# Moving the local projections, transposes and value products to later steps of a hand-written tile order

## The chip, the cores and the metric

The kernel runs on one core of one Trainium2 chip. The metric is the device time of one launch in microseconds, the median of several runs. All times here are microseconds unless a row says ns.

## What is computed

The input is 32 sequences of 512 tokens with 256 features, all in fp32. Each sequence goes through two blocks.

- An attention block with 16 heads of 16 dimensions, whose four projections carry a rank-8 LoRA term, then `x = layernorm(x + attention(x))`.
- A block with a light and a heavy branch. The light branch is a layernorm, a qkv projection to 8 heads of 64 dimensions, attention inside windows of 64 tokens over the window before, the own one and the one behind, and an output projection. The heavy branch picks tokens by an iterative balancing of scores (50 rounds of a logsumexp) and runs full attention over them. Then `x = layernorm(x + heavy + light)`.

The light branch's attention is all that the change moves:

```
q, k, v = split(layernorm(x) @ Wqkv.T)          # 512 x 512 each
sim  = einsum(q, expand(k)) * SCALE             # a window against three windows
attn = softmax(where(valid, sim, -1e9))
o    = einsum(attn, expand(v))                  # then o @ Wout.T
```

## The kernel before, in words

The program has two parts. The first does everything but the heavy branch and takes some four fifths of the time; the second (`run_heavy`) does the heavy branch and the last layernorm. The change touches the first only.

The first part is a software pipeline over the sequences, written out by hand. A phase works on several sequences at once: it loads and projects one ("load"), takes the row maxima of the scores of the next ("next"), does the softmax attention of the current one ("cur"), and runs the rest of the one before ("prev"): normalization, output projection, layernorm, and the whole local attention. The "tail" piece projects the local attention's result of the sequence before that. 31 phases have both "cur" and "prev"; one more has "prev" alone and the balancing rounds on ScalarE and VectorE.

A phase has 16 x 4 slots. In what follows a slot is numbered 4m + k, from 0 to 63. Every engine has its own in-order queue, and each walks through the same slots and waits on semaphores.

- In every even slot TensorE does two score products of the current and two of the next sequence (L937 and L950). ScalarE takes the first pair with one exp over 128 x 1024 (L584), VectorE takes the second with one row maximum over 128 x 1024 (L695). L937 of a slot waits for the exp of the even slot before, L950 for the maximum of the even slot before: each pair has two PSUM banks and no second set.
- In every slot with k = 1 TensorE does `values` (L804), the product of the probabilities and v.
- Between these, `tiles_of` (line 60) says which other products a slot holds. Each such tile goes into one of three PSUM banks in turn (`bank`, line 376). A tile waits until the tile three places before it in this sequence has been copied out (line 811); `TAKEN_BY` (line 52) says whether ScalarE or VectorE copies it.

The tiles of the local attention are these. `lp 0` to `lp 11` are the projections (L205 to L207; lp 0 to 7 give q and k, lp 8 to 11 give v). `S n` are local scores (L874, L879, L886), always issued in pairs into two banks; VectorE takes their maxima (L703 to L706), ScalarE their exps (L563). The even S of a pair has its exps in the slot where it is issued, the odd one two slots later. After four S tiles VectorE takes reciprocals (L757), and GpSimd multiplies the probabilities by them (L531, L534). `T n` are transposes of the probabilities, of four 128 x 128 pieces for even n and three for odd n (L901). VectorE copies the even ones (L747), ScalarE the odd ones (L624). `O n` is the product with v of four transposed tiles T 4n to T 4n + 3 (L912, 20 matmul passes); ScalarE copies it (L626). `mx n` transposes the row maxima of the next sequence (L815), and VectorE copies it (L667, L668).

From slot 26 on there are four cycles of eight slots, p = 0 to 3, and a rest, p = 4, from slot 58. A place in a cycle is called a step, 0 to 7. Step 0 and step 4 hold the S pairs of the cycle. The T tiles of a cycle belong to the S tiles of the cycle before, so cycle 0 has none and holds the lp tiles 9, 8, 11 and 10 in their place. Slots 33 and 49, the last steps of cycles 0 and 2, end with an mx tile, as do slots 17 and 63.

Of the kernel before, what the change touches and what calls it, by code (L numbers as in the profile page):

```python
# [11 lines left out]
ACT = mybir.ActivationFunctionType  # L12
# [6 lines left out]
T = S // P  # L19
# [13 lines left out]
LP_ORDER = (0, 4, 1, 5, 2, 6, 3, 7, 8, 9, 10, 11)  # L33
# [15 lines left out]
BY_ACT, BY_DVE = 0, 1  # L49
# [5 lines left out]
    "lp": lambda name: int(name.split()[1]) % 2, "S": lambda name: BY_ACT, "T": lambda name: 1 - int(name.split()[1]) % 2,  # L55
    "O": lambda name: BY_ACT, "lz": lambda name: BY_DVE,
}


def tiles_of(m, k, has):  # L60

    names = []
    at_ = 4 * m + k
    if "tail" in has and at_ in (1, 2):
        names.append(f"lz {at_ - 1}")
    if "prev" in has:
        if m == 0:
            names.append(f"tok {k}")
        names += {5: ["aT 0"], 6: ["aT 1"], 8: ["y 0", "y 1"], 14: ["xl 0"], 15: ["xl 1"], 20: ["rt"], 63: ["O 3"]}.get(at_, [])
        if 17 <= at_ < 25:  # L70
            names.append(f"lp {LP_ORDER[at_ - 17]}")
        p, step = divmod(at_ - 26, 8)
        if 0 <= p < 4:
            if step in (0, 4):
                names += [f"S {4 * p + step // 2}", f"S {4 * p + step // 2 + 1}"]
            if step in (1, 3, 5, 6):
                n = (1, 3, 5, 6).index(step)
                names.append(f"T {4 * p - 4 + n}" if p else f"lp {(9, 8, 11, 10)[n]}")
            if step == 7 and p:
                names.append(f"O {p - 1}")  # L80
        if p == 4 and step < 4:
            names.append(f"T {12 + step}")
    if "load" in has:
# [51 lines left out]
def block_kernel(nc, x, xT, wq, wk, wv, wo, aq, ak, av, ao, bq_, bk_, bv_, bo_,  # L135
# [3 lines left out]
    with ctx:  # L139
# [132 lines left out]
        with ExitStack() as c1:  # L272
# [27 lines left out]
            alT = qkl[:, 0:M2, :]  # L300
# [54 lines left out]
            def run(phases):  # L355
# [30 lines left out]
                with nc.Block() as block:  # L386
# [150 lines left out]
                    def _(act):  # L537
                        for f, (p, par, has) in enumerate(phases):
# [38 lines left out]
                            for m in range(16):  # L577
                                for k in range(4):
# [10 lines left out]
                                    for name in tiles_of(m, k, has):  # L589
# [30 lines left out]
                                        elif kind == "T":  # L620
# [3 lines left out]
                                            ins = nc.scalar.activation(pTl[:, at_:at_ + 3 * P], b[:, 0:3 * P], ACT.Copy)  # L624
                                        elif kind == "O":
                                            ins = nc.scalar.activation(alT[:, n, :], b, ACT.Copy)  # L626
                                        ins.then_inc(c_act, 1)
# [22 lines left out]
                    def _(dve):  # L650
# [7 lines left out]
                        for f, (p, par, has) in enumerate(phases):  # L658
# [30 lines left out]
                            for m in range(16):  # L689
                                for k in range(4):  # L690
# [5 lines left out]
                                    for name in tiles_of(m, k, has):  # L696
# [44 lines left out]
                                        elif kind == "lp":  # L741
                                            ins = nc.vector.tensor_copy(vl[:, n - 2 * M2, :], b)
                                        elif kind == "T":
                                            if n == 0 and "load" in has:
# [749 lines left out]
```

## Time and profile before

| | us |
|---|---|
| median of 3 runs (4892.91 to 4896.12) | 4893.03 |
| profiled execution | 4882.3 |
| its span | 4880.6 |
| TensorE busy in the span | 4339.8 (89%) |
| VectorE busy | 3103.3 (64%) |
| ScalarE busy | 2532.9 (52%) |
| GpSimd busy | 1289.9 (26%) |

The profiled execution's own time is 1.7 us over its span and 10.7 us under the median of the runs. Busy time counts instructions in flight; the ends of matmuls are modelled, and a matmul's record is longer than the distance to the next one, so a TensorE that is 89% busy is not at 89% of its peak. How far it is held up is read from the waits and from the distances between starts.

### The profile page before, as it was taken

The numbers are of one execution on the slowest core, as the hardware profiler recorded it, in microseconds if no ns is written. First come the engines' busy times: TensorE is split into PE (matmuls) and PEld (weight loads), VectorE is DVE, ScalarE is ACT, GpSimd is POOL, SyncE is SP. The second block draws the span as 40 slices with busy tenths as digits, with TensorE's granted clock in tenths as the row PEclk, the third lists the DMA queues.
The fourth block names the chain that finished last, engine by engine and source line by source line (L and its number), as shares of the span: only waits on it lengthen the run. The fifth ranks groups of instructions, "written<-read, shape, count | busy, mean of one in ns | idle before, by whom it ended". The sixth has DMA issues, their size and how long they took to land. (4 is left out here: it accounts for less than half of the span.)

```text
span 4880.6 us, 76833 instructions
## 1 busy us (share of the span) xinstructions
PE 4339.8 (89%) x27192; PEld 2672.7 (55%) x27192; DVE 3103.3 (64%) x6175; ACT 2532.9 (52%) x5407; POOL 1289.9 (26%) x1367
## 2 busy tenths in 40 slices
PE   3799999999999999999999999999998529999998
PEld 1355555555555555555555555555554318888887
DVE  3566666666666666666666666666663466766665
ACT  0355555555555555555555555555566524444443
POOL 1022222222222222222222222222222114344433
PEclk8899999999999999999999999999999759999998
DMA  3222222121222212122211222211110011222221
GB/s 108 75 64 70 72 62 66 62 62 62 69 67 66 65 62 62 62 65 74 62 62 62 68 70 68 66 62 62 59 39 14 15 38 64 65 73 76 73 65 61
DMA packets 192662, 307.38 MB, mean 63 GB/s; under 512 B 40416, under 2 KB 80288, under 8 KB 192288
## 3 DMA queue, kind: packets, MB, share of 16 engines
q1 hardware_dynamic: 192288, 302.48, 19.8%
q8 instruction: 225, 3.69, 0.3%
q14 instruction: 149, 1.22, 0.1%
HBM read 182.52 MB, written 117.70 MB: 62 GB/s over the span
## 5 line engine op out<-in xcount | busy, mean ns | idle before, releaser
L695 DVE TENSOR_REDUCE nmax<-PS 128x2 f32<-128x1024 f32 x1024 | 1252.3, 1223 | 705.8 <-PE PS L950 705.4
L584 ACT ACTIVATE probs<-PS 128x1024 f32<-128x1024 f32 x1024 | 1048.0, 1023 | 565.8 <-PE PS L937 562.3
L531 POOL TENSOR_TENSOR pl_own<-pl_own,recl 128x768 f32<-128x768 f32 x192 | 281.5, 1466 | 1183.2 <-DVE recl L757 1183.2
L937 PE MATMUL PS<-qs,ks 50*128 50x512 f32 x2048 | 517.5, 502 | 28.8 <-ACT probs L584 25.8
L804 PE MATMUL PS<-probs,vx 128*17 128x512 f32 x4096 | 540.8, 600 | 0.0
L950 PE MATMUL PS<-ks,qs 48*128 48x512 f32 x2048 | 441.7, 426 | 65.2 <-DVE nmax L695 47.0
L563 ACT ACTIVATE pl_own<-PS,nml 128x256 f32<-128x256 f32 (+1 forms) x768 | 337.1, 450 | 111.0 <-DVE nml L706 64.5
L937 PEld LDWEIGHTS PS<-qs,ks 50*128 50x128 f32 x2048 | 192.4, 185 | 362.8 <-issue 255.5
L912 PE MATMUL PS<-qk,vl 128*64 128x256 f32 (+3 forms) x2560 | 229.0, 325 | 95.7 <-ACT qk L624 95.4
L912 PEld LDWEIGHTS PS<-qk,vl 128*64 128x64 f32 x2560 | 190.5, 139 | 216.8 <-ACT qk L624 192.3
L205 PE MATMUL PS<-xlT,wl 128*128 128x512 f32 x512 | 224.7, 439 | 68.1 <-DVE xlT L763 68.1
L1249 ACT ACTIVATE ph<-PS,nmh 128x257 f32<-128x257 f32 x256 | 118.3, 475 | 313.9 <-DVE nmh L1280 313.9
L901 PE MATMUL PS<-ident,pl_own 128*128 128x128 f32 x1344 | 234.1, 292 | 47.1 <-ACT xn L563 32.5
L950 PEld LDWEIGHTS PS<-ks,qs 48*128 48x128 f32 x2048 | 199.2, 190 | 128.8 <-DVE nmax L695 88.1
L901 PEld LDWEIGHTS PS<-ident,pl_own 128*128 128x128 f32 x1344 | 141.9, 142 | 214.5 <-ACT xn L563 113.6
L506 POOL TENSOR_TENSOR xn<-xn,b_o 128x1024 f32<-128x1024 f32 x32 | 75.6, 2364 | 629.1 <-DMA xn<-in_x_dram 629.1
L531 POOL TENSOR_TENSOR xn<-xn,recl 128x768 f32<-128x768 f32 x64 | 93.8, 1466 | 548.6 <-DVE recl L757 548.6
L920 PE MATMUL PS<-wlo,qkl 128*128 128x256 f32 x1024 | 236.5, 384 | 0.9 <-ACT qkl L626 0.9
L616 ACT ACTIVATE qkl<-PS 128x512 f32<-128x512 f32 x128 | 76.6, 598 | 264.1 <-PE PS L207 263.9
L879 PE MATMUL PS<-qkl 64*128 64x256 f32 x1536 | 211.7, 381 | 0.0
L920 PEld LDWEIGHTS PS<-wlo,qkl 128*128 128x128 f32 x1024 | 190.9, 191 | 35.6 <-DVE x L750 10.8
L207 PE MATMUL PS<-xlT,wl 128*128 128x512 f32 x512 | 206.2, 403 | 0.0
(232 smaller groups left out, 8977.0 us busy)
## 6 DMA issues: line engine op xcount, KB each, us to landing
parts_d<-parts SPq DMA_DIRECT2D x256, 256.0 KB, 2.0
qs<-parts_d SPq DMA_DIRECT2D x768, 64.0 KB, 2.2
ks<-parts_d SPq DMA_DIRECT2D x768, 64.0 KB, 2.2
xT_s<-in_xT_dram SPq DMA_DIRECT2D x32, 512.0 KB, 3.7
xn<-in_x_dram SPq DMA_DIRECT2D x32, 512.0 KB, 3.8
norm_d<-xn SPq DMA_DIRECT2D x32, 512.0 KB, 2.6
light_d<-x SPq DMA_DIRECT2D x32, 512.0 KB, 3.2
norm<-norm_d SPq DMA_DIRECT2D x32, 512.0 KB, 4.9
```

The costliest lines, as they stand in the source:

```text
L205: nc.tensor.matmul(out_, a(LO), b(HI), start=start, stop=False)
L531: nc.gpsimd.tensor_tensor(wide, wide, recl[:, h, 0:3].rearrange("p (j a) -> p j a", a=1) .broadcast_to([P, 3, 2 * P]), ALU.mult).then_inc( ...
L563: ins = nc.scalar.activation(to[:, 2 * P * j:2 * P * j + wide], b[:, 2 * P * (j % 2):2 * P * (j % 2) + wide], ACT.Exp, bias=nml[:, h, j:j ...
L584: nc.scalar.activation(probs[:, 2 * (n % 3):2 * (n % 3) + 2, :], PS[:, 2:4, :], ACT.Exp).then_inc(s_p, 1)
L695: nc.vector.reduce_max(top[:, u // 2 % 4, u % 2, :], PS[:, 0:2, :], AX.X, negate=True).then_inc(s_max, 1)
L804: ins = nc.tensor.matmul(PS[32 * r:32 * r + W1, PV_BANK, :], vx[par][:, t, 4 * hg + r, :], probs[:, 2 * ((32 * curs + 2 * m + r // 2) % 3) ...
L879: ins = nc.tensor.matmul(into[r][:, at_], q[r][:, j * P - WIN:j * P + WIN], k[r][:, (j - 1) * P:(j + 1) * P], start=False, stop=True, skip ...
L901: ins = nc.tensor.transpose(b[:, at_ * P:(at_ + 1) * P], piece, ident[:, :])
L912: ins = nc.tensor.matmul(b[D2 * r:D2 * r + D2, first:last], vl[:, kb, D2 * (2 * n + r):D2 * (2 * n + r + 1)], pTl[:, from_:from_ + last - ...
L920: ins = nc.tensor.matmul(b[:, E * (t % 2):E * (t % 2) + E], alT[:, m, t * P:(t + 1) * P], wlo[:, m, :], start=m == 0, stop=m == M2 - 1)
L937: ins = nc.tensor.matmul(PS[:, 2 + a, :], ks[par][rows, slot, t * P:(t + 1) * P], qs[par][rows, slot, :], start=True, stop=True)
L950: ins = nc.tensor.matmul(PS[:, a, :], qs[1 - par][rows, slot, t * P:(t + 1) * P], ks[1 - par][rows, slot, :], start=True, stop=True)
```

## The change

Four things change in the table of slots, and one in who copies.

- The eight projections lp 0 to lp 7 move one slot later, from slots 17 to 24 to slots 18 to 25.
- The four T tiles of a cycle move from steps 1, 3, 5, 6 to steps 2, 3, 5, 7. In cycle 0 the projections lp 9, 8, 11, 10 move the same way.
- O 0, O 1 and O 2 move from step 7 of cycles 1, 2 and 3 to step 1 of cycles 2 and 3 and, for O 2, to step 0 of the rest p = 4, ahead of T 12. O 3 stays in slot 63.
- The O tiles are copied by VectorE in place of ScalarE.

```
--- before.py
+++ after.py
@@ -53,7 +53,7 @@
     "mx": lambda name: BY_DVE, "tok": lambda name: BY_DVE, "aT": lambda name: BY_ACT, "y": lambda name: BY_DVE,
     "qk": lambda name: BY_ACT, "v": lambda name: BY_DVE, "rt": lambda name: BY_ACT, "xl": lambda name: BY_ACT,
     "lp": lambda name: int(name.split()[1]) % 2, "S": lambda name: BY_ACT, "T": lambda name: 1 - int(name.split()[1]) % 2,
-    "O": lambda name: BY_ACT, "lz": lambda name: BY_DVE,
+    "O": lambda name: BY_DVE, "lz": lambda name: BY_DVE,
 }
 
 
@@ -67,19 +67,19 @@
         if m == 0:
             names.append(f"tok {k}")
         names += {5: ["aT 0"], 6: ["aT 1"], 8: ["y 0", "y 1"], 14: ["xl 0"], 15: ["xl 1"], 20: ["rt"], 63: ["O 3"]}.get(at_, [])
-        if 17 <= at_ < 25:
-            names.append(f"lp {LP_ORDER[at_ - 17]}")
+        if 18 <= at_ < 26:
+            names.append(f"lp {LP_ORDER[at_ - 18]}")
         p, step = divmod(at_ - 26, 8)
         if 0 <= p < 4:
             if step in (0, 4):
                 names += [f"S {4 * p + step // 2}", f"S {4 * p + step // 2 + 1}"]
-            if step in (1, 3, 5, 6):
-                n = (1, 3, 5, 6).index(step)
+            if step == 1 and p > 1:
+                names.append(f"O {p - 2}")
+            if step in (2, 3, 5, 7):
+                n = (2, 3, 5, 7).index(step)
                 names.append(f"T {4 * p - 4 + n}" if p else f"lp {(9, 8, 11, 10)[n]}")
-            if step == 7 and p:
-                names.append(f"O {p - 1}")
         if p == 4 and step < 4:
-            names.append(f"T {12 + step}")
+            names += (["O 2"] if step == 0 else []) + [f"T {12 + step}"]
     if "load" in has:
         for n, place in enumerate(((1, 0), (1, 3), (2, 1), (2, 2))):
             if (m, k) == place:
@@ -622,8 +622,6 @@
                                                 act.wait_ge(s_split, 8 * (loads + 1))
                                             at_ = 2 * HALF * (n % 4 // 2) + 4 * P
                                             ins = nc.scalar.activation(pTl[:, at_:at_ + 3 * P], b[:, 0:3 * P], ACT.Copy)
-                                        elif kind == "O":
-                                            ins = nc.scalar.activation(alT[:, n, :], b, ACT.Copy)
                                         ins.then_inc(c_act, 1)
                                     if "prev" in has and (m, k) == (3, 0):
 
@@ -740,6 +738,8 @@
                                             ins = nc.vector.tensor_scalar(qkl[:, n, :], b, D2 ** -0.5 if n < M2 else 1.0, None, ALU.mult)
                                         elif kind == "lp":
                                             ins = nc.vector.tensor_copy(vl[:, n - 2 * M2, :], b)
+                                        elif kind == "O":
+                                            ins = nc.vector.tensor_copy(alT[:, n, :], b)
                                         elif kind == "T":
                                             if n == 0 and "load" in has:
                                                 dve.wait_ge(s_split, 8 * (loads + 1))
```

TensorE's queue at the end of cycle 2 of a phase (slots 48 and 49) and the start of cycle 3, with what each row waits for. s_p counts the exps of L584, s_max the maxima of L695, c_act and c_dve the copies of ScalarE and VectorE. Before:

```order
L901 MATMUL PS<-ident,pl_own 128x128 [waits s_lnorm,c_act]
L901 MATMUL PS<-ident,pl_own 128x128 x2
L804 MATMUL PS<-probs,vx 17x512 [waits s_p]
L804 MATMUL PS<-probs,vx 17x512 x3
L912 MATMUL PS<-qk,vl 64x192 [waits c_dve,c_act]
L912 MATMUL PS<-qk,vl 64x192
L912 MATMUL PS<-qk,vl 64x256 x4
L912 MATMUL PS<-qk,vl 64x128 x2
L912 MATMUL PS<-qk,vl 64x64 x2
L815 MATMUL PS<-ident,nmax 16x128 [waits s_max,c_dve]
L937 MATMUL PS<-qs,ks 128x512 [waits s_p]
```

The same place now:

```order
L804 MATMUL PS<-probs,vx 17x512 [waits s_p]
L804 MATMUL PS<-probs,vx 17x512 x3
L901 MATMUL PS<-ident,pl_own 128x128 [waits s_lnorm,c_act]
L901 MATMUL PS<-ident,pl_own 128x128 x2
L815 MATMUL PS<-ident,nmax 16x128 [waits s_max,c_act]
L937 MATMUL PS<-qs,ks 128x512 [waits s_p]
L937 MATMUL PS<-qs,ks 128x512
L950 MATMUL PS<-ks,qs 128x512 [waits s_max]
L950 MATMUL PS<-ks,qs 128x512
L874 MATMUL PS<-far,halves 128x512 [waits c_dve,c_act]
L874 MATMUL PS<-far,halves 128x512
L879 MATMUL PS<-qkl 128x256 x4
```

T 7 (L901 x3 in all) has moved behind `values`, O 1 (L912) has left the slot and stands behind the S pair of the next cycle, and mx 2 (L815), which waited for a copy of VectorE, now waits for one of ScalarE.

TensorE's queue in slots 17 and 18 of a phase, where the first projection waits for the low part of the normalized input (s_xlo). Before:

```order
L804 MATMUL PS<-probs,vx 17x512 [waits s_p]
L804 MATMUL PS<-probs,vx 17x512 x3
L205 MATMUL PS<-xlT,wl 128x512 [waits s_xlo,c_act]
L206 MATMUL PS<-xlT,wl 128x512
L207 MATMUL PS<-xlT,wl 128x512
L205 MATMUL PS<-xlT,wl 128x512
L206 MATMUL PS<-xlT,wl 128x512
L207 MATMUL PS<-xlT,wl 128x512
L815 MATMUL PS<-ident,nmax 16x128 [waits s_max,c_act]
L937 MATMUL PS<-qs,ks 128x512 [waits s_p]
```

The same place now:

```order
L804 MATMUL PS<-probs,vx 17x512 [waits s_p]
L804 MATMUL PS<-probs,vx 17x512 x3
L815 MATMUL PS<-ident,nmax 16x128 [waits s_max,c_act]
L937 MATMUL PS<-qs,ks 128x512 [waits s_p]
L937 MATMUL PS<-qs,ks 128x512
L950 MATMUL PS<-ks,qs 128x512 [waits s_max]
L950 MATMUL PS<-ks,qs 128x512
L205 MATMUL PS<-xlT,wl 128x512 [waits s_xlo,c_act]
L206 MATMUL PS<-xlT,wl 128x512
```

mx 0 and the score products of slot 18 now stand ahead of the projection lp 0.

## Rows read from the trace of the kernel before

**Rows 1.** Stretches: length, busy PE, PEld, DVE, ACT, POOL, then clock, DMA share, GB/s
```profile
1994.33:2013.62 19.29, 17.03 (x86) 10.10 (x83) 11.81 (x19) 8.55 (x14) 3.33 (x3) 1.00 0.31 112
2013.62:2026.83 13.21, 13.21 (x85) 7.05 (x81) 8.70 (x13) 8.81 (x22) 0.74 (x1) 1.00 0.00 1
2026.83:2039.44 12.61, 10.96 (x91) 5.76 (x90) 8.95 (x15) 8.66 (x23) 5.02 (x7) 1.00 0.34 92
2039.44:2051.83 12.39, 11.17 (x96) 5.87 (x93) 8.39 (x13) 8.77 (x24) 3.55 (x5) 1.00 0.40 101
2051.83:2064.15 12.32, 11.02 (x91) 5.82 (x90) 8.95 (x15) 9.15 (x24) 3.38 (x5) 1.00 0.01 3
2064.15:2072.30 8.15, 8.13 (x66) 4.25 (x63) 5.43 (x7) 5.09 (x7) 1.73 (x2) 1.00 0.00 0
```

**Rows 2.** Waits of TensorE over the span: us in total, times, longest
```profile
PE PS L912 <- ACT qk L624: 95.4, 98, 7.9
PE PS L205 <- DVE xlT L763: 68.1, 32, 2.8
```

**Rows 3.** Timeline, slot 17: start, duration, engine, line; in brackets idle before
```profile
1993.35 1.05 PE L804 MATMUL PS<-probs,vx 128*17 128x512 f32 x8
...
1995.47 1.03 DVE L763 TENSOR_TENSOR xlT<-oT,xlT 128x512 fp32r<-128x512 f32 x1
...
1996.65 0.47 PE L205 MATMUL PS<-xlT,wl 128*128 128x512 f32 x1 [2.26 <-DVE xlT L763]
...
1998.12 0.27 PE L815 MATMUL PS<-ident,nmax 128*16 128x128 f32 x1
```

**Rows 4.** Timeline of cycle 2, from its first score product to mx 2
```profile
2039.44 0.51 PE L937 MATMUL PS<-qs,ks 50*128 50x512 f32 x2
...
2040.03 0.39 PE L874 MATMUL PS<-far,halves 64*128 64x512 bf16 x2
...
2040.23 1.23 DVE L695 TENSOR_REDUCE nmax<-PS 128x2 f32<-128x1024 f32 x1 [3.02 <-PE PS L950]
...
2041.21 0.66 PE L901 MATMUL PS<-ident,xn 128*128 128x128 f32 x4
...
2041.80 0.50 PE L937 MATMUL PS<-qs,ks 50*128 50x512 f32 x2
...
2042.09 0.48 ACT L563 ACTIVATE pl_own<-PS,nml 128x256 f32<-128x256 f32 x1 [1.02 <-DVE nml L706]
...
2042.46 1.05 PE L804 MATMUL PS<-probs,vx 128*17 128x512 f32 x8
...
2042.57 0.68 DVE L747 COPY qk<-PS 128x512 f32<-128x512 f32 x1
...
2043.00 1.02 ACT L584 ACTIVATE probs<-PS 128x1024 f32<-128x1024 f32 x1
...
2043.44 0.55 PE L901 MATMUL PS<-ident,xn 128*128 128x128 f32 x3
...
2044.71 0.22 ACT L563 ACTIVATION_READ_ACCUMULATOR pl_own<-PS,nml 128x1 f32 x1
...
2044.99 0.28 PE L874 MATMUL PS<-far,halves 64*128 64x256 bf16 x2
...
2046.01 0.66 PE L901 MATMUL PS<-ident,pl_own 128*128 128x128 f32 x4
...
2047.76 0.55 PE L901 MATMUL PS<-ident,pl_own 128*128 128x128 f32 x3 [0.43 <-ACT pl_own L563]
...
2049.29 0.51 ACT L624 ACTIVATE qk<-PS 128x384 f32<-128x384 f32 x1
...
2049.95 1.74 PE L912 MATMUL PS<-qk,vl 128*64 128x192 f32 x20 [0.66 <-ACT qk L624]
...
2051.62 0.28 PE L815 MATMUL PS<-ident,nmax 128*16 128x128 f32 x1
2051.72 0.60 ACT L626 ACTIVATE qkl<-PS 128x512 f32<-128x512 f32 x1 [1.92 <-PE PS L912]
```

More of the change, by code:

```diff
@@ L55 @@
     "lp": lambda name: int(name.split()[1]) % 2, "S": lambda name: BY_ACT, "T": lambda name: 1 - int(name.split()[1]) % 2,
-    "O": lambda name: BY_ACT, "lz": lambda name: BY_DVE,
+    "O": lambda name: BY_DVE, "lz": lambda name: BY_DVE,
 }
@@ L69, in tiles_of @@
         names += {5: ["aT 0"], 6: ["aT 1"], 8: ["y 0", "y 1"], 14: ["xl 0"], 15: ["xl 1"], 20: ["rt"], 63: ["O 3"]}.get(at_, [])
-        if 17 <= at_ < 25:
-            names.append(f"lp {LP_ORDER[at_ - 17]}")
+        if 18 <= at_ < 26:
+            names.append(f"lp {LP_ORDER[at_ - 18]}")
         p, step = divmod(at_ - 26, 8)
@@ L75, in tiles_of @@
                 names += [f"S {4 * p + step // 2}", f"S {4 * p + step // 2 + 1}"]
-            if step in (1, 3, 5, 6):
-                n = (1, 3, 5, 6).index(step)
+            if step == 1 and p > 1:
+                names.append(f"O {p - 2}")
+            if step in (2, 3, 5, 7):
+                n = (2, 3, 5, 7).index(step)
                 names.append(f"T {4 * p - 4 + n}" if p else f"lp {(9, 8, 11, 10)[n]}")
-            if step == 7 and p:
-                names.append(f"O {p - 1}")
         if p == 4 and step < 4:
-            names.append(f"T {12 + step}")
+            names += (["O 2"] if step == 0 else []) + [f"T {12 + step}"]
     if "load" in has:
@@ L624, in _ @@
                                             ins = nc.scalar.activation(pTl[:, at_:at_ + 3 * P], b[:, 0:3 * P], ACT.Copy)
-                                        elif kind == "O":
-                                            ins = nc.scalar.activation(alT[:, n, :], b, ACT.Copy)
                                         ins.then_inc(c_act, 1)
@@ L742, in _ @@
                                             ins = nc.vector.tensor_copy(vl[:, n - 2 * M2, :], b)
+                                        elif kind == "O":
+                                            ins = nc.vector.tensor_copy(alT[:, n, :], b)
                                         elif kind == "T":
```

## The prediction

> **What bounds the kernel now.** I read the stretches first, then who waits for whom, then the timeline of one phase. The stretches give the lengths of the parts of a phase that the change touches: slots 17 to 25 take 19.29 us, cycle 0 13.21, cycles 1, 2 and 3 12.61, 12.39 and 12.32, the rest 8.15 [rows 1]. In each TensorE is busy nearly all the time and ScalarE and VectorE two thirds to three quarters of it, at a granted clock of 1.00. So TensorE's queue sets the pace, and what a change of order can give back are its waits. The list of waits names two that the change speaks of: the value product O waits 98 times for ScalarE's copy of the odd T tile (L912 for L624, 95.4 us), and the first projection waits 32 times for the low part of the input (L205 for L763, 68.1 us) [rows 2].
>
> The timeline of cycle 2 shows what else there is [rows 4]. Its own starts give TensorE's work: 0.59 us for a pair of score products (39.44 to 40.03), 1.18 for an early S pair, 0.59 for a T of four pieces, 0.98 for `values` (42.46 to 43.44), 1.03 for a late S pair (44.98 to 46.01), 1.67 for O (49.95 to 51.62). Against them three waits stand out. The late S pair starts at 44.99; without waits it would at 43.44 + 0.48 + 0.58 = 44.50. T 7 starts at 47.76 instead of 46.01 + 0.59 + 0.58 = 47.18, as ScalarE is late with the even S of the pair, whose bank it takes. And O starts at 49.95 instead of 47.76 + 0.48 + 0.98 = 49.22, since the copy of T 7 (L624) ends at 49.80. Together 0.49 + 0.58 + 0.73 = 1.8 us, so the cycle has 10.6 us of work. Cycles 1 and 3 wait 2.2 and 1.9 us by the same sum (12.61 and 12.32 less 10.4, there being no mx tile).
>
> **The projections, slots 17 to 25.** `values` start at 93.35 and need 0.98, so TensorE is free at 94.33; lp 0 starts at 96.65 [rows 3]. The wait of 2.3 us is VectorE's, whose subtraction L763 ends at 96.50, and it stays where it is. But mx 0 (0.20) and the score pair of slot 18 (0.59) now stand ahead of lp 0 and are done inside the wait, and the exp and the maximum of slot 18 start that much earlier. Both find their inputs: the maximum of slot 16 ended at about 94.96. Slot 18's maximum waits in VectorE's queue until the rest of slot 17 is done, about 98.3, ends at 99.5, and slot 20 asks for it at 99.6. Gain 0.79, of which I take 0.73, as the small matmul behind slot 20's scores may come 0.06 early for its input. The last projection falls into slot 25, and slots 26 and 27 keep only scores and the first S pair, 1.77 us: slot 28's L950 must wait for slot 26's maximum (0.79 us from L937 to its start and 1.23 for itself in cycle 2, somewhat more where a copy stands ahead), **0.2 us lost**.
>
> **Cycle 1** loses O (1.67) and keeps 8.8 us of work. ScalarE and VectorE still have four exps (1.02) and four maxima (1.23), four S tiles and the T copies (0.51 and 0.68), so their queues bind at some places. In order of time: step 2's L950 waits 0.2 for step 0's maximum, step 4's scores 0.1 for the exp that stands behind the first S tile, the late S pair 0.3 for the odd S tile's exps (a wait that cycle 2 has now, [rows 4]), the scores of the next cycle 0.35 for step 6's maximum, which follows the copy of T 2. That is 9.8 us.
>
> **Cycle 2** has O 0 at step 1, with T 3's copy two steps back: no wait. Step 2's scores start at 3.46 us after step 0's, their exp runs from 4.0 to 5.0, and the exps of S 9 (0.9, by 43.90 to 44.93 of [rows 4]) end at 5.93. T 5 comes three places behind S 9 in the ring now and is ready at 5.71: **a new wait of 0.26 us**. The step 4 waits are gone, as step 2's exp and maximum had three microseconds. T 7 is ready at 10.3 and its bank at 10.2. mx 2 is ready at 10.76, but three places before it stands S 11, whose exps follow step 6's exp (10.1 to 11.1) and end at 11.97: **a new wait of 1.26 us**. With mx the cycle ends at 12.2.
>
> **Cycle 3** has T 9's wait of 0.26 like T 5's. At its end there is no mx tile, and the scores of slot 58 wait for step 6's exp (11.12) and maximum (11.65), 0.73 in all: 11.5 us. **The rest** has O 2 in addition, 1.70 us. It waits 0.4 for the copy of T 11; T 14 waits 0.2 for GpSimd's multiplication, O 3 0.1 for T 15's copy; before, 0.4 us of waits stood here. That makes 8.15 - 0.4 + 1.7 + 0.7 = 10.2 us.
>
> **The copies of O** go from ScalarE (0.60) to VectorE, where a copy of the same size takes 0.68 [rows 4]. On VectorE the copy of O 0 runs at 3.65 to 4.33, ahead of step 2's maximum, which could start at 4.4: it is covered by TensorE's time for O. Step 0's S maxima end before it, at 3.4. What waits behind it is that maximum and, next, the T copy; if the cover went, 0.68 would fall on each of three O tiles. I count 0. The Trainium skill (Perfetto Trace Analysis, section Optimizing Scalar/DVE Operations) speaks against this edit: an access to PSUM costs about 125 ns on VectorE and 51 ns on ScalarE. By that, an estimate from the page, four copies a phase in 31 phases would add 9 us if all lay on the path; by the rows' 0.08 each it is 10 us, and off the path nothing.
>
> **The sum.** Cycles 1 to 3 and the rest: 12.61 + 12.39 + 12.32 + 8.15 = 45.47 before, 9.8 + 12.2 + 11.5 + 10.2 = 43.7 after, 1.77 less. With 0.73 and -0.20 a phase gets 2.3 us shorter. 31 phases: 71 us. The phase with the balancing rounds runs on the chain between ScalarE and VectorE; there O's copy leaves one side of it for the other, and I count 0 with 5 us either way. The heavy part does not change. Against the profiled execution's 4882.3 us that gives 4811; the median of the runs is 10.7 higher, so 4893 - 71 = **4822 us**. About 0.2%, 10 us, is what a measurement can tell from no change.
>
> **The rivals.**
>
> *The new waits do not come.* T 5, T 9 and mx 2 together are 1.8 us of new waits that I worked out from ScalarE's queue. If ScalarE, rid of O's copy, is always ahead, the gain is 4.1 us a phase, 127 us: 4766 us. For it: ScalarE is 71% busy in cycle 2. Against: the exps of S 11 start only after step 6's exp, which follows S 10, in the order that the cycle has now [rows 4]. Chance 0.07.
>
> *ScalarE is later than I have it.* Each of the three tiles then waits 0.5 us longer, the gain is 0.8 us a phase, 25 us: 4868 us. For it: in cycle 2 the exp of step 2 starts at 43.00, 1.2 us behind its L937, where 0.6 is enough [rows 4]. Chance 0.15.
>
> *VectorE takes the place of ScalarE.* The copy of O stands ahead of a maximum on which the next L950 depends. If three of four lie on the path, 3 x 0.68 = 2.0 us of the 2.3 are gone: 4893 - 9 = 4884 us. For it: the margin in front of step 2's maximum is under 0.1 us. Against: that maximum is not asked for until 2 us after its end. The page named above would put a few microseconds on top. Chance 0.07.
>
> *It gets slower.* The place is the ring of three banks: T 5, T 9 and mx 2 now each stand right behind an odd S tile, the last that ScalarE gets to. If ScalarE is one exp late there (1.02 us), each waits that much longer, 3.06 us a phase against the gain of 2.3: 0.76 lost, 24 us, 4917 us. It decides from 0.77 us of lateness at each of the three. For it: the exp of step 2 is 0.6 us late now, and ScalarE's work in these cycles is 8.7 us of 12.4. Against: with O ahead of step 2, ScalarE is through with the S tile before that exp is due. Chance 0.08.
>
> *The order was not what bound it.* TensorE's starts are so dense that waits only shift: 4893 us. Against: the clock is 1.00 and the waits are seen as gaps in the starts. Chance 0.04.
>
> **How the numbers follow.** My forecast, the sum with waits off by a few tenths, has 0.59: 4790 to 4860 us. With the first two rivals, faster by over 0.2% has 0.59 + 0.07 + 0.15 = 0.81, less 0.01 for their edges: 0.80. Within 0.2%: 0.07 + 0.04 and part of the edges, 0.12. Slower: 0.08. The range of 8 in 10 reaches from 4785, part of the way to the rival with more gain, to 4880, past the later ScalarE.
>
> **What would show it.** Right: L912's wait for L624 falls from 98 times and 95 us to some 40 us, most of it in the balancing phase; lp 0's wait for L763 falls from 2.3 to 1.5 us; cycle 1 takes 9.8 us, the rest 10.2; L815 waits over 1 us for L563 once in a phase, at slot 49; T 5 and T 9 wait 0.3 us for L563. Wrong: L950 waits more for L695 than before behind L626's successor on VectorE, or mx 2, T 5 and T 9 wait over 0.7 us longer each, or a phase from its first to its last slot is not 2 to 3 us shorter.

## The result, and where the profile of after differs

The changed kernel takes 4771.43 us (median of four runs, 4761.33 to 4782.11) against 4892.97 us of before on the same chip. The ratio is 0.9753, with a 95% interval of 0.9732 to 0.9773: 121 us less, where the prediction had 71. The profiled execution took 4765.55 us with a span of 4763.8, so 116.8 us less span than before. The forecast had the direction and most of the mechanism, and its range, 4785 to 4880, missed the result on the fast side.

First the stretches of after, as those of [rows 1]: slot 18 to slot 25, cycle 0 to cycle 3, the rest. Columns: length, busy PE, PEld, DVE, ACT, POOL, then granted clock, DMA share, GB/s. The last row is two microseconds out of another phase.

```profile
1933.68:1952.16 18.48, 17.34 (x86) 10.16 (x82) 11.05 (x18) 8.48 (x14) 3.58 (x3) 1.00 0.32 116
1952.16:1965.36 13.20, 13.20 (x83) 7.16 (x83) 9.19 (x14) 8.13 (x22) 0.67 (x1) 1.00 0.00 1
1965.36:1974.80 9.44, 9.24 (x71) 4.39 (x71) 8.53 (x14) 8.12 (x20) 2.94 (x4) 1.00 0.25 66
1974.80:1986.88 12.08, 10.99 (x94) 5.67 (x93) 9.59 (x16) 9.30 (x27) 3.61 (x4) 1.00 0.49 130
1986.88:1997.75 10.87, 10.60 (x92) 5.50 (x91) 9.14 (x15) 7.92 (x20) 3.60 (x4) 1.00 0.08 22
1997.75:2008.19 10.44, 9.86 (x84) 5.72 (x84) 7.17 (x11) 4.96 (x10) 3.61 (x4) 1.00 0.01 2
...
1151.83:1153.83 2.00, 2.00 (x7) 1.52 (x6) 1.69 (x5) 0.99 (x2) 1.34 (x1) 0.50 0.15 55
```

Cycles 1 to 3 and the rest take 42.83 us instead of 45.47 [rows 1], and cycle 0 is as long as before. The work of O has moved from cycles 1 to 3 into cycles 2, 3 and the rest. The busy TensorE in those four rows is 40.69 of 42.83 us, so about 2 us of gaps are left. Second, the waits of TensorE over the span, as in [rows 2]: total, times, longest.

```profile
PE PS L950 <- DVE nmax L693: 47.7, 86, 2.2
PE PS L205 <- DVE xlT L763: 35.0, 29, 2.8
PE PS L912 <- ACT qk L624: 32.5, 36, 9.1
...
PE PS L815 <- ACT pl_own L563: 25.9, 30, 0.9
```

O's wait for the T copy went from 98 times and 95.4 us to 36 times and 32.5; with it went 63 us. The wait of lp 0 fell from 68.1 to 35.0 us. L950's wait for the maximum stayed (47.0 us, 85 times, in before). New is L815's (mx 2) for the exps L563, 30 times, 0.87 us each.

Third, the timeline of the same phase of after, in order: slots 17 and 18; the beginning of cycle 0; the last maximum of cycle 1 and the first L950 of cycle 2; cycle 2, from slot 44 to mx 2 in slot 49; and the end of cycle 3 with slot 58.

```profile
1932.69 1.05 PE L804 MATMUL PS<-probs,vx 128*17 128x512 f32 x8
...
1933.08 1.22 DVE L693 TENSOR_REDUCE nmax<-PS 128x2 f32<-128x1024 f32 x1
...
1933.68 0.28 PE L815 MATMUL PS<-ident,nmax 128*16 128x128 f32 x1
...
1933.88 0.50 PE L937 MATMUL PS<-qs,ks 50*128 50x512 f32 x2
...
1934.35 0.50 PE L950 MATMUL PS<-ks,qs 48*128 48x512 f32 x2
...
1934.82 1.03 DVE L763 TENSOR_TENSOR xlT<-oT,xlT 128x512 fp32r<-128x512 f32 x1
...
1936.00 0.47 PE L205 MATMUL PS<-xlT,wl 128*128 128x512 f32 x1 [1.14 <-DVE xlT L763]
...
1952.50 0.39 PE L950 MATMUL PS<-ks,qs 48*128 48x512 f32 x2
...
1952.93 1.23 DVE L693 TENSOR_REDUCE nmax<-PS 128x2 f32<-128x1024 f32 x1
...
1954.21 0.51 PE L950 MATMUL PS<-ks,qs 48*128 48x512 f32 x2
...
1973.87 1.22 DVE L693 TENSOR_REDUCE nmax<-PS 128x2 f32<-128x1024 f32 x1
...
1975.14 0.49 PE L950 MATMUL PS<-ks,qs 48*128 48x512 f32 x2
...
1978.52 0.69 DVE L742 COPY qkl<-PS 128x512 f32<-128x512 f32 x1 [0.40 <-PE PS L912]
...
1980.94 0.55 PE L901 MATMUL PS<-ident,xn 128*128 128x128 f32 x3 [0.22 <-ACT pl_own L563]
...
1984.79 1.02 ACT L584 ACTIVATE probs<-PS 128x1024 f32<-128x1024 f32 x1
...
1985.25 0.55 PE L901 MATMUL PS<-ident,pl_own 128*128 128x128 f32 x3
...
1986.39 0.22 ACT L563 ACTIVATION_READ_ACCUMULATOR pl_own<-PS,nml 128x1 f32 x1
...
1986.67 0.28 PE L815 MATMUL PS<-ident,nmax 128*16 128x128 f32 x1 [0.87 <-ACT pl_own L563]
...
1996.67 1.02 ACT L584 ACTIVATE probs<-PS 128x1024 f32<-128x1024 f32 x1
...
1996.88 1.22 DVE L693 TENSOR_REDUCE nmax<-PS 128x2 f32<-128x1024 f32 x1
...
1997.75 0.51 PE L937 MATMUL PS<-qs,ks 50*128 50x512 f32 x2
...
1998.15 0.50 PE L950 MATMUL PS<-ks,qs 48*128 48x512 f32 x2
```

The reader sees the planned order: mx 0 and slot 18's scores stand between `values` (1932.69) and lp 0 (1936.00), and of the wait of 2.26 us [rows 3] 1.14 us are left. L950 starts 0.47 us behind L937 and not 0.34, right behind the end of slot 16's maximum (1934.30); this costs nothing as long as lp 0 can't start yet. T 5 waits 0.22 us and mx 2 waits 0.87, both for exps of an odd S tile (L563), as the prediction had them queued.

One phase is not enough, however. The table takes every phase with "cur" but the first two and the last, cut at the starts of the slots' L937 in the timeline: the median of each part, the mean of the phase, and in how many of 28 phases the granted clock is 0.79 instead of 1.00 over eight microseconds, read from 4.3 us behind slot 16's L937. Slots 16 to 25 stand together, since the change moves work between them.

| us | before | after | projections alone | T and O alone | O copy alone | after, O on ScalarE |
|---|---|---|---|---|---|---|
| slots 0 to 15 | 33.46 | 33.46 | 33.46 | 33.47 | 33.46 | 33.46 |
| slots 16 to 25 | 23.33 | 22.55 | 22.57 | 23.31 | 23.30 | 22.54 |
| cycle 0 | 13.21 | 13.19 | 13.22 | 13.16 | 13.21 | 13.19 |
| cycle 1 | 12.62 | 9.44 | 12.62 | 9.44 | 12.61 | 9.44 |
| cycle 2 | 12.38 | 12.07 | 12.38 | 12.08 | 12.38 | 12.07 |
| cycle 3 | 12.33 | 10.88 | 12.34 | 10.90 | 12.72 | 10.89 |
| rest | 8.15 | 10.44 | 8.14 | 10.45 | 8.15 | 10.44 |
| phase, mean | 115.92 | 112.07 | 114.73 | 113.14 | 116.06 | 112.13 |
| phases at 0.79 | 10 | 2 | 1 | 8 | 5 | 3 |

Each column is one profiled execution. The phase gets 3.85 us shorter, times 31 is 119 us. Of it 2.65 us are in cycles 1 to 3 and the rest, and 0.75 to 0.78 in slots 16 to 25 of an ordinary phase. The remaining 0.4 us is in the last line of the table, which the prediction did not have.

Outside the table, the profiled executions of before, after and five of the experiments reach the second phase with "cur" after 220 to 222 us, and those of the other seven (e1, e2, e6 to e9 and e11) after 229 to 233, at a lower granted clock; whether the edit or the execution brings this about is open.

### What the clock does behind lp 0's wait

Two phases of before, both with the same wait; first those eight microseconds of each (columns as above):

```profile
601.64:609.64 8.00, 5.95 (x20) 4.16 (x21) 5.12 (x12) 2.54 (x4) 3.32 (x3) 0.79 0.51 176
718.57:726.57 8.00, 5.96 (x29) 3.95 (x29) 5.73 (x13) 3.63 (x7) 3.33 (x3) 1.00 0.50 164
```

The same two places in the timeline of before, and two subtractions L763 in different phases with GpSimd's instruction near them:

```profile
603.69 0.77 PE L205 MATMUL PS<-xlT,wl 128*128 128x512 f32 x1 [2.26 <-DVE xlT L763]
604.25 0.63 PE L206 MATMUL PS<-xlT,wl 128*128 128x512 f32 x1
...
715.19 1.27 POOL L500 TENSOR_TENSOR parts<-qk,parts 128x512 fp32r<-128x512 f32 x1 [0.81 <-DMA parts_d<-parts]
...
715.42 1.59 DVE L763 TENSOR_TENSOR xlT<-oT,xlT 128x512 fp32r<-128x512 f32 x1 [0.28 <-ACT xlT L613]
...
720.61 0.47 PE L205 MATMUL PS<-xlT,wl 128*128 128x512 f32 x1 [2.25 <-DVE xlT L763]
720.91 0.40 PE L206 MATMUL PS<-xlT,wl 128*128 128x512 f32 x1
...
2223.89 0.69 DVE L763 TENSOR_TENSOR xlT<-oT,xlT 128x512 fp32r<-128x512 f32 x1 [0.28 <-ACT xlT L613]
...
2226.02 1.28 POOL L500 TENSOR_TENSOR parts<-qk,parts 128x512 fp32r<-128x512 f32 x1 [3.16 <-DMA parts_d<-parts]
```

In the first, TensorE comes out of its wait of 2.26 us with matmuls of 0.63 us, in the second with such of 0.40. The granted clock is 0.79 on the mean in the one and 1.00 in the other; this is called a fall here, and within such a fall a stretch of 2 us shows 0.50 (the last row of after's stretches), the lower of the two levels, 1.2 instead of 2.4 GHz. A phase with a fall has 24.8 us in slots 16 to 25, one without 23.3: 1.5 us each. Before has ten of them in 28 phases, after two. That is 8 x 1.5 / 28 = 0.43 us a phase, 13 us in all. The rows of the prediction came from one phase, and that one had no fall. Nor does the wait's length tell: in the phases that fell it was 2.25 to 2.29 us, in those that did not, but for two, 2.25 to 2.50. The Trainium skill (TensorE: Matmul & The Clock Gate, section HAM oscillation — how this bites in real kernels) describes the same course of events for waits of some 3 to 5 us for a DMA: TensorE waits between two groups of matmuls, is throttled, and the next group starts at half the clock, every time. The trace agrees in kind, but here the wait is 2.26 us, and a fall goes with it in 10 of 28 phases.

(The expectations below speak of 11 such phases in before; by the cut of this table they are 10.)

### The profile page after: what moved, and what is told of

Same layout as the page of the kernel before. It is cut to its first block and busy times, and to the rows that moved or that the text cites. A ratio compares the mean times of both kernels' runs of the same rounds, so it can differ in the third digit from the quotient of the medians.

```text
span 4763.8 us, 76928 instructions
## 1 busy us (share of the span) xinstructions
PE 4317.6 (91%) x27192; PEld 2655.4 (56%) x27192; DVE 3185.0 (67%) x6303; ACT 2464.9 (52%) x5279; POOL 1297.2 (27%) x1367
## 5 line engine op out<-in xcount | busy, mean ns | idle before, releaser
L584 ACT ACTIVATE probs<-PS 128x1024 f32<-128x1024 f32 x1024 | 1048.1, 1024 | 663.8 <-PE PS L937 663.2
L937 PE MATMUL PS<-qs,ks 50*128 50x512 f32 x2048 | 514.7, 498 | 15.9 <-ACT probs L584 13.0
L950 PE MATMUL PS<-ks,qs 48*128 48x512 f32 x2048 | 442.8, 428 | 65.7 <-DVE nmax L693 47.7
L563 ACT ACTIVATE pl_own<-PS,nml 128x256 f32<-128x256 f32 (+1 forms) x768 | 336.6, 449 | 116.7 <-DVE nml L702 59.8
L937 PEld LDWEIGHTS PS<-qs,ks 50*128 50x128 f32 x2048 | 193.0, 183 | 323.0 <-issue 233.1
L950 PEld LDWEIGHTS PS<-ks,qs 48*128 48x128 f32 x2048 | 197.8, 189 | 140.7 <-DVE nmax L693 100.1
L901 PEld LDWEIGHTS PS<-ident,pl_own 128*128 128x128 f32 x1344 | 141.7, 142 | 233.9 <-ACT xn L563 94.6
L912 PE MATMUL PS<-qk,vl 128*64 128x256 f32 (+3 forms) x2560 | 229.0, 326 | 32.8 <-ACT qk L624 32.5
L901 PE MATMUL PS<-ident,pl_own 128*128 128x128 f32 x1344 | 233.2, 291 | 22.6 <-ACT pl_own L563 12.8
L912 PEld LDWEIGHTS PS<-qk,vl 128*64 128x64 f32 x2560 | 179.1, 139 | 110.6 <-ACT qk L624 51.4
L624 ACT ACTIVATE qk<-PS 128x384 f32<-128x384 f32 x256 | 127.9, 500 | 146.2 <-PE PS L901 146.2
```

Of the source, the lines that this page charges most:

```text
L563: ins = nc.scalar.activation(to[:, 2 * P * j:2 * P * j + wide], b[:, 2 * P * (j % 2):2 * P * (j % 2) + wide], ACT.Exp, bias=nml[:, h, j:j ...
L584: nc.scalar.activation(probs[:, 2 * (n % 3):2 * (n % 3) + 2, :], PS[:, 2:4, :], ACT.Exp).then_inc(s_p, 1)
L901: ins = nc.tensor.transpose(b[:, at_ * P:(at_ + 1) * P], piece, ident[:, :])
L912: ins = nc.tensor.matmul(b[D2 * r:D2 * r + D2, first:last], vl[:, kb, D2 * (2 * n + r):D2 * (2 * n + r + 1)], pTl[:, from_:from_ + last - ...
L937: ins = nc.tensor.matmul(PS[:, 2 + a, :], ks[par][rows, slot, t * P:(t + 1) * P], qs[par][rows, slot, :], start=True, stop=True)
L950: ins = nc.tensor.matmul(PS[:, a, :], qs[1 - par][rows, slot, t * P:(t + 1) * P], ks[1 - par][rows, slot, :], start=True, stop=True)
```

## The experiments

Before was measured beside each group of runs: 4887.2 us for e1 to e4, 4889.1 for e5 to e7, 4887.3 for e8 to e11 and 4887.2 for e12. Differences are worked out from the ratio and its interval.

**The projections alone** (label e1_projections), before with this edit:

```diff
-        if 17 <= at_ < 25:
-            names.append(f"lp {LP_ORDER[at_ - 17]}")
+        if 18 <= at_ < 26:
+            names.append(f"lp {LP_ORDER[at_ - 18]}")
```

> Before, with the eight projections one slot later and nothing else. Theory A (two causes of the surplus: a fall of the granted clock that follows the wait for lp 0 in 11 of 28 phases of before, and waits in the cycles that I sized too large): the order gives 0.75 us in each of 31 phases, 23 us, and with the shorter wait the falls go too, 0.45 us a phase on the mean, 14 us; 4893 - 37 = 4856 us, slots 16 to 25 at 22.55 us in nearly all phases, at most 3 of 28 with a granted clock below 0.9 behind lp 0. Theory B (the falls have nothing to do with that wait): 4893 - 23 = 4870 us, and about 11 of 28 phases still show the fall. Cycles 0 to 3 and the rest stay within 0.1 us of before's medians by both; a cycle 0 that gets 0.2 us longer would be the loss that I had predicted.

Measured 4859.74 us, ratio 0.9939 (0.9922 to 0.9955): 30 us less, 22 to 38. Slots 16 to 25 take 22.57 us, one of 28 phases falls, and cycle 0 is not longer (13.22). The pattern is that of theory A, the time lies between the two theories, with theory A's 37 us at the end of the interval. So the timed runs alone do not separate them, the count of phases does.

**T and O alone** (label e2_tiles), before with

```diff
-            if step in (1, 3, 5, 6):
-                n = (1, 3, 5, 6).index(step)
+            if step == 1 and p > 1:
+                names.append(f"O {p - 2}")
+            if step in (2, 3, 5, 7):
+                n = (2, 3, 5, 7).index(step)
...
-            if step == 7 and p:
-                names.append(f"O {p - 1}")
...
-            names.append(f"T {12 + step}")
+            names += (["O 2"] if step == 0 else []) + [f"T {12 + step}"]
...
+                                        if 4 * m + k in (44, 52):
+                                            n = (4 * m + k - 44) // 8
+                                            act.wait_ge(c_full, full(f, f"O {n}"))
+                                            nc.scalar.activation(alT[:, n, :], bank(f, f"O {n}"), ACT.Copy).then_inc(c_act, 1)
...
-                                        if TAKEN_BY[kind](name) != BY_ACT:
+                                        if TAKEN_BY[kind](name) != BY_ACT or 4 * m + k in (43, 51) and kind == "O":
```

> Before, with the T and O tiles (and the last four projections) at the change's slots, the projections of slots 17 to 24 as before, O still copied by ScalarE, in slots 44 and 52 behind the exps of the odd S tile. Theory A (the gain of cycles 1 to 3 and the rest is that of the tiles' places): 2.65 us less a phase, 82 us, so 4811 us; cycle 1 at 9.4, cycle 2 at 12.1, cycle 3 at 10.9, the rest at 10.4 us; falls of the clock behind lp 0 in about 11 of 28 phases as before, slots 16 to 25 at 23.3 or 24.8 us. Rival (the places give the gain only together with O's copy on VectorE): ScalarE is one copy, 0.60 us, later in cycles 2, 3 and the rest, up to 1.8 us a phase, 56 us, so up to 4867 us.

Measured 4801.07 us, ratio 0.9819 (0.9798 to 0.9841): 88 us less, 78 to 99. All cycles have the lengths of after, and eight phases fall. 30 and 88 make 118 us; after has 121. The two parts of the change add up, and neither needs the other.

**O's copy alone** (label e3_o_vector): before with `"O": lambda name: BY_DVE` and the copy in VectorE's branch instead of ScalarE's.

> Before, with the copies of O on VectorE and nothing else. Theory A: the copy lies beside TensorE's work on either engine, 4893 us within 5 us. Rival 1: it is ScalarE's lateness that the waits for the T copies in the cycles show, and without O's copy ahead of the first exps of each cycle up to 0.6 us in three cycles go away, 56 us, 4837 us. Rival 2: on VectorE it delays the maximum that the next scores wait for, 0.68 us in up to three cycles, 63 us, 4956 us.

Measured 4888.43 us, ratio 1.0000 (0.9989 to 1.0012). It neither helps nor hurts in the timed runs. The trace shows a cost all the same, 0.39 us in cycle 3, which would be 12 us, and five falls instead of ten. Whether fewer falls pay for it in every run, or this one profile had few, stays open.

**After with O on ScalarE** (label e4_o_scalar): the table's entry and ScalarE's copy back as in before, with the added lines and the changed condition of the second experiment.

> After, with the copies of O on ScalarE again (for O 0 and O 1 in slots 44 and 52, behind the exps of the odd S tile). Theory A: 4771 us within 5 us, since the copy has 5 us before its bank is asked for. Rival: the engine of the copy is part of the gain; ScalarE's exps of the later S tile come 0.6 us later in cycles 2 and 3, T 5, T 9 and mx 2 wait that much more, 1.8 us a phase, 56 us, 4827 us.

Measured 4775.01 us, ratio 0.9761 (0.9740 to 0.9781), which is after's within the intervals, and every part of the phase is as long as in after. The engine of this copy makes no difference here that a measurement shows. What ties it to the change is another thing: in ScalarE's order a copy in slot 43 or 51 would come ahead of the exps of the odd S tile, which that engine runs in slots 44 and 52, though the S tile stands ahead in the ring. Banks are handed back by counting each engine's finished tiles, so ScalarE can only take O behind those exps, and VectorE can take it at once.

**The wait filled, in two doses** (labels e5_filled_wait and e8_filled_short), before with

```diff
+                                    if n == 0:
+                                        for _ in range(4):
+                                            nc.tensor.matmul(b, ident[:, :], w_v[:, :, :].rearrange("p c e -> p (c e)"), start=True, stop=True)
```

ahead of the wait for the low part of the input, and with `range(2)` in the second.

> Before, with four matmuls of 128x512 ahead of lp 0's wait for the low part of the input; their result is overwritten by lp 0 and used by nothing. The order and the wait's end stay as they are, but TensorE works through some 2 us of the 2.3 us. Theory A (the falls of the granted clock come from TensorE standing still in that wait): at most 2 of 28 phases fall below 0.9 behind lp 0, slots 16 to 25 at 23.3 us, 0.45 us a phase less on the mean, 14 us, so 4873 us against 4887. Theory B (the falls are chance, or are set by what stands in the heavier stretch behind): 5 to 11 of 28 phases fall as in before and the two runs near it, 4887 us. If the matmuls take longer than the wait, each 0.1 us of it adds 3 us.

> Before, with two of the unused matmuls of 128x512 ahead of lp 0's wait. Four took 3.4 us and made lp 0 1.1 us late; two take 1.7 of the 2.3 us, so lp 0 starts when VectorE lets it. Theory A (a fall comes from TensorE standing still there for over 2 us): no or one phase of 28 falls, slots 16 to 25 at 23.3 us, 14 us less than before, 4875 against 4889. Theory B (the matmuls only helped in the run before this one because they were late): about as many falls as before, 5 to 11, 4889 us.

Four such matmuls take 3.4 us, 0.86 each, and lp 0 starts 1.1 us late: 4909.53 us, ratio 1.0043 (1.0030 to 1.0055), slower. But no phase of 28 falls. With two, 1.7 us of work in the 2.3, lp 0 is not late, slots 16 to 25 take 23.2 to 23.3 us in most phases, and again none falls:

```profile
612.25:620.25 8.00, 7.75 (x33) 4.37 (x32) 5.79 (x13) 3.63 (x7) 3.33 (x3) 1.00 0.54 174
```

That run took 4872.31 us, ratio 0.9969 (0.9959 to 0.9979): 15 us less, 10 to 20, for work that computes nothing, and 3 us from its expectation. Nothing else was changed, so the falls come from TensorE standing still in this wait, and the run prices them. Over all profiles of this study: with the wait at about 2.3 us 23 of 84 phases fall, with 1.1 us 7 of 112, with the wait filled to within 0.6 us or shorter than that 0 of 196.

**mx 2 four slots later** (label e6_mx_later), after with

```diff
-        if k == 1 and m in (4, 8, 12):
+        if k == 1 and m in (4, 8, 13):
```

> After, with the transposition of the third group of maxima (mx 2) in slot 53 instead of 49. Theory A (mx 2 waits 0.87 us only because its bank is that of S 11): the wait goes, cycle 2 takes 11.0 us instead of 12.07, cycle 3 takes the tile itself, 0.2 us, 11.1 instead of 10.88; 0.87 us a phase less, 27 us, so 4744 us against 4771. Rival (the tile only hands the wait on, as every tile of cycle 3 now stands one place further from the exps that it waits for, or the next score pair waits for ScalarE instead): cycle 2 gets shorter but cycle 3 longer by as much, 4771 us within 6 us.

Measured 4763.12 us, ratio 0.9739 (0.9726 to 0.9752): 128 us less than before, 121 to 134, some 7 more than after, where 27 were expected; by the intervals it can't be told from after. The parts tell more. Cycle 2 takes 11.06 us, 1.01 less: mx 2's wait and its own time are gone. Cycle 3 takes 11.39, 0.51 more, of which only 0.2 is the tile. In the timeline of this kernel, cycle 3:

```profile
1882.15 0.55 PE L901 MATMUL PS<-ident,pl_own 128*128 128x128 f32 x3 [0.22 <-ACT pl_own L563]
1882.53 0.27 PE L815 MATMUL PS<-ident,nmax 128*16 128x128 f32 x1
1882.73 0.50 PE L937 MATMUL PS<-qs,ks 50*128 50x512 f32 x2
```

mx 2 does not wait there, but T 9 ahead of it still does, and from one pair of slots to the next it is 0.24, 0.11 (the tile's among them), 0.07 and 0.11 us longer: with TensorE earlier, it meets ScalarE and VectorE again. So a third of the gain was handed on. By the traces 0.50 us a phase are left, 15 us. Of these the profiled execution loses most again ahead of the second phase, which it reaches at 229.5 us and after at 220.7: the 28 phases of the table are 12.8 us shorter together, the span only 2.3.

**The same with unused matmuls** (labels e7_mx_later_filled and e9_mx_later_one_filler): two and one of them ahead of lp 0's wait.

> After, with mx 2 in slot 53 and two matmuls of 128x512 ahead of lp 0's wait, whose result nothing uses. Theory A: as the run with mx 2 alone, 4744 us, less 1.5 us for each phase that falls there (2 of 28 in after), so 4741 us, and no phase below 0.9. Rival: two of these matmuls reach beyond the end of the wait (1.5 us) and lp 0 starts later, 3 us for each 0.1 us.

> After, with mx 2 in slot 53 and one unused matmul of 128x512 (0.86 us) inside lp 0's wait of 1.5 us. Theory A: lp 0 is not late, slots 16 to 25 at 22.55 us in all phases, none falls; against the run with mx 2 alone (4763 us, 1 of 28 phases fell) 1 to 3 us less, 4761 us, which a measurement can hardly tell. Rival: the matmul reaches beyond the wait's end all the same, 0.2 us a phase, 4769 us.

Two gave 4772.41 us, ratio 0.9761 (0.9748 to 0.9775): they take longer than the wait, slots 16 to 25 got 0.5 us longer, the rival of the expectation, as two take 1.7 us; the expectation for four had counted with some 2 us, which is 0.5 each. One gave 4758.44, ratio 0.9734 (0.9720 to 0.9747), as expected, which is no difference to the kernel without it. No phase falls in either.

**VectorE's second subtraction early** (label e10_low_part_early), before with

```diff
-                                    if "prev" in has and (m, k) in ((3, 3), (4, 0)):
-
-                                        n = m - 3
-                                        dve.wait_ge(s_xhi, 2 * prevs + n + 1)
...
+                                    if "prev" in has and (m, k) == (3, 3):
+                                        for n in range(2):
+                                            dve.wait_ge(s_xhi, 2 * prevs + n + 1)
...
```

> Before, with VectorE's second subtraction for the low part of the input (L763, n = 1) ahead of slot 16's maximum and v tile, right behind the first one. It measures what lp 0's wait is made of. Theory A (VectorE's order alone makes the wait): the subtraction ends at about the time at which TensorE gets there, lp 0 waits 0 to 0.1 us, slots 16 to 25 take 21.0 to 21.1 us, 2.25 us less, and with no long wait no clock falls: 31 x 2.25 + 14 = 84 us less than 4889, 4805 us. Rival 1 (beside GpSimd both subtractions take 1.6 us): lp 0 still waits 0.3 us, 4814 us. Rival 2 (slot 16's maximum, 0.7 to 1.6 us later, holds up slot 18's and the following L950, so that the time comes back): at most 20 us less, 4870 us.

Measured 4810.48 us, ratio 0.9846 (0.9832 to 0.9859): 75 us less, 69 to 82. Slots 16 to 25 take 20.99 to 21.17 us in all 28 phases, and none falls, as theory A had it; the phase is 2.75 us shorter (113.17). 31 times that would be 85 us, but the 28 phases of the table are 77.0 us shorter together and the whole span 77.6 (4803.0 against 4880.6), so the stretches outside the table gave almost nothing; this agrees with the timed runs. The wait came from the place of one instruction in VectorE's queue, of 1.03 us [rows 3], behind a maximum and a v tile that nobody asked for yet.

**All places together** (label e11_all_places): the last edit, the cycles of after, mx 2 in slot 53, and the projections back at slots 17 to 24.

> After, with the projections back at slots 17 to 24, the second subtraction early as in the run before this one, and mx 2 in slot 53. If the parts add up: slots 16 to 25 at 21.05 us instead of 22.55 (1.5 us a phase less than the run with mx 2 later), the cycles as in that run (13.2, 9.44, 11.06, 11.39, the rest 10.44), phase 110.0 us, no falls: 4763 - 47 - 2 = 4714 us. Rival (with the wait for lp 0 gone, slot 18's L950 waits for the late maximum of slot 16): up to 0.9 us a phase of it is lost, 4742 us.

Measured 4711.98 us (4708.60 to 4715.68), ratio 0.9639 (0.9626 to 0.9652): 176 us less than before, 55 more than after took off. It beats both kernels. Its stretch from the end of `values` in slot 17 to slot 25:

```profile
1910.23:1927.19 16.96, 16.96 (x86) 10.08 (x82) 11.47 (x20) 8.55 (x14) 3.33 (x3) 1.00 0.35 127
```

And its timeline around lp 0, in the phase ahead of that:

```profile
1797.37 2.61 DVE L762 TENSOR_TENSOR xlT<-oT,xlT 128x512 fp32r<-128x512 f32 x2 [0.28 <-ACT xlT L613]
...
1799.26 1.05 PE L803 MATMUL PS<-probs,vx 128*17 128x512 f32 x8
...
1800.24 0.50 PE L205 MATMUL PS<-xlT,wl 128*128 128x512 f32 x1
1800.25 1.22 DVE L693 TENSOR_REDUCE nmax<-PS 128x2 f32<-128x1024 f32 x1
```

Both subtractions end at 1799.98, 0.26 us ahead of TensorE, which has no gap in the whole stretch. The stretch is 2.33 us shorter than in [rows 1], and the phases all lie between 109.95 and 110.07 us, where those of before lie between 114.07 and 117.01.

**The early subtraction in after** (label e12_low_part_early_after):

> After, with VectorE's second subtraction early and nothing else; the projections stay one slot later. It tells whether that place of theirs is worth anything once the wait for lp 0 is gone. Theory A (it pays only because it fills a wait): slot 18's scores now come ahead of lp 0, and their L949 asks at 0.54 us behind the end of the values, while slot 16's maximum ends about 1.25 us behind it; it waits 0.7 us, slots 16 to 25 take 21.75 us against 21.02 with the projections one slot earlier, 22.55 in after. That is 0.8 us a phase less than after, 25 us, and the 2 to 3 us of the falls: 4744 us. Rival (the place saves its 0.75 us in any case): slots 16 to 25 at 20.3 us, 4771 - 70 - 3 = 4698 us.

Measured 4761.50 us, ratio 0.9751 (0.9737 to 0.9765): no different from after. Slots 16 to 25 take 21.9 to 22.3 us in most phases, none of 28 phases shows 0.79, and with the projections one slot earlier it was 21.02. In the timeline, slot 18 and the small matmul of slot 20:

```profile
1817.51 0.50 PE L936 MATMUL PS<-qs,ks 50*128 50x512 f32 x2
...
1818.58 0.50 PE L949 MATMUL PS<-ks,qs 48*128 48x512 f32 x2 [0.57 <-DVE nmax L693]
...
1822.83 0.27 PE L844 MATMUL PS<-ident,rs 128*8 128x128 f32 x1 [0.16 <-DVE rs L782]
```

The sign is theory A's: the scores of slot 18 now wait 0.57 us for slot 16's maximum. The place of the projections that gained 0.75 us loses over 1 us once the wait that it filled is gone. The size is not: 0.3 us a phase was gained over after instead of 0.8. The idle times in brackets make 0.73 us; by the distances from one L936 to that of the next even slot, slot 18 takes 4.43 us instead of 3.59 in the same phase of e10, and slot 20 takes 5.14 instead of 4.84, together 1.14 of the 1.25 us by which the stretch is longer there.

## Why the prediction missed

**Slots 17 to 25** were right in size: 0.73 us predicted, 0.75 to 0.78 in the pattern of ordinary phases, and the projections alone show the same (22.57 against 23.33). lp 0 starts 2.33 us behind the end of `values`, as before (2.32), and what stands ahead of it is done inside that. "Both find their inputs" was not quite so: slot 18's L950 comes 0.13 us late behind slot 16's maximum, which the remaining wait hides.

**The clock was left out.** The sentence "the clock is 1.00" was read from one phase. Over all phases it was not so in ten of 28. The shorter wait avoids most falls, 13 us by the table; the filled wait prices all of them at 15 us (10 to 20). The count belongs to one execution: with the same wait it was 10, 8 and 5 in three kernels. This is the first failed step, and a whole term of the sum was missing, not mis-sized.

**"Slot 28's L950 must wait for slot 26's maximum, 0.2 us lost"** did not happen: cycle 0 takes 13.19 us. The timeline shows slot 26's maximum start at 1952.93, 0.43 us behind its L950 and 0.77 behind its L937, and end at 1954.16; TensorE gets to slot 28's L950 at 1954.21. I had set the maximum's end against the time of slot 28's L937 and not of its L950, 0.34 us later, and had added something for a copy that delays nothing. 6 us.

**The waits in the cycles** were the mis-sized terms. Cycle 1 was given 9.8 us and took 9.44, cycle 2 12.2 and took 12.07, cycle 3 11.5 and took 10.88, the rest 10.2 and took 10.44: 43.7 against 42.83, 0.87 us a phase, 27 us. Cycle 1's part is one wait that did not come: the next scores were to wait 0.35 us for step 6's maximum, which ends at 1975.09, 0.29 us behind their L937 but 0.05 ahead of their L950 (1975.14). The greatest piece is the end of cycle 3: slot 58's scores were to wait 0.73 us in all, for an exp ending at 11.12 and a maximum at 11.65. They ended at 10.81 (1997.69) and 11.22 (1998.10), while TensorE was ready at 10.75, as worked out (11.5 less 0.73); by the timeline's own starts it waits 0.12 and 0.06. mx 2 was given 1.26 us and waits 0.87, as its exps end 0.2 us earlier and TensorE comes 0.2 us later. T 5 and T 9 were given 0.26 and wait 0.22: here the ring was read rightly. So at the ends of cycles 2 and 3 ScalarE's and VectorE's queues, followed over several instructions, came out 0.2 to 0.4 us too late. The rest missed the other way. Its new waits came as forecast, 0.37 and 0.17 us for 0.4 and 0.2, but the 0.4 us of old waits that the prediction took off were mostly not there: [rows 1] has TensorE busy for 8.13 of 8.15 us.

Together 71 + 13 + 6 + 27 = 117 us, and the spans differ by 116.8. That they meet so closely is partly luck, as the 13 us rest on two counts of falls.

**O's copies** were costed 0 and cost nothing that the runs show (4775 with them on ScalarE, 4771 on VectorE, one within the interval of the other). The row of VectorE's copy has 0.69 us, ScalarE's had 0.60 [rows 4]; the difference lies off the path. The Trainium skill's page that the prediction names, Perfetto Trace Analysis, has VectorE's access to PSUM as the dearer one too; the trace agrees, with 0.09 us.

**The rivals.** That the new waits do not come is refuted in kind: they came, 0.22, 0.22 and 0.87 us. The time that it gave, 4766, is near the result for another reason. That ScalarE is later, that VectorE takes its place, that it gets slower, and that the order was not what bound it all fell. The signs to look for were met in L912 (32.5 us, predicted 40), in T 5 and T 9 and in cycle 1 to 0.4 us; "L815 waits over 1 us once in a phase" came at 0.87, and lp 0's wait fell to 1.14 us, not 1.5. L950's wait for the maxima, a sign of being wrong, did not grow (47.7 us after 47.0), but a phase got 3.85 us shorter and not "2 to 3".

## What to carry to other kernels

Read every phase of a repeated pattern, not one: a count of the odd ones shows the term that was missing, some 13 of 121 us. When a change fills a wait with other work, look first at what the wait is for; here one VectorE instruction stood behind two that nobody needed yet, and moving it was worth 75 us in before, two and a half times what filling the wait with the projections' later place was (30). And two remedies for one wait do not add: with both the place of the projections turned from a gain of 0.75 us a phase into a loss of 1.2.

## What the runs showed of the hardware

With TensorE's wait at about 2.3 us the granted clock falls from 1.00 to 0.50 for a time in 23 of 84 phases and not in the others, although the waits are alike (2.25 and 2.26 us in the two shown); with waits of 1.1 us it fell in 7 of 112. Each fall adds 1.5 us. Which phases it strikes, the length of the wait does not tell.

The subtraction L763 takes 1.59 us when GpSimd's L500 runs beside it and 0.69 when it does not (the timeline of before, above); the second one of a phase takes 1.03 in both kernels. The Trainium skill (SBUF — State Buffer, section Who interferes with whom) says that a VectorE instruction with two inputs in SBUF is held off by a GpSimd instruction that reads SBUF until that one ends. By that rule it would be 1.04 us of waiting until 716.46 and 0.69 of work, 1.73 against 1.59 measured; the trace agrees to within 0.14 us. Where GpSimd's work fell elsewhere, in two phases of before, lp 0 waited 1.16 and 0.87 us instead of 2.26, and slots 16 to 25 took 22.2 and 21.9 us instead of 23.3. So about half of that wait goes with where GpSimd's instruction falls; no run moved it by itself.
